# Where x is normalised in the front stage of a two-level expert kernel, and which engine copies u out of PSUM

## The chip, the cores and the metric

The kernel runs on one core of a Trainium2 chip. The metric is the device time of one execution in microseconds (us). Engines: TensorE (PE in the profile; its weight loads are PEld), VectorE (DVE), ScalarE (ACT), GpSimd (POOL) and SyncE (SP), which here only issues DMAs.

## The reference

The kernel has a graph layer and two levels of experts. Only the graph layer's input side is touched here:

```python
# x: (2048, 256), adj: (2048, 2048), W: (256, 256), all float32
xn = (x - mean(x)) / sqrt(var(x) + 1e-5)          # by rows
dis = (adj.sum(axis=1) + 1e-8) ** -0.5
x1 = x + (dis[:, None] * adj * dis[None, :]) @ xn @ W.T + b
...                                               # routing and two expert levels on x1
```

## The kernel before

The rows of x and adj are cut into 16 blocks of 128. The front stage brings in one block after the other. It computes u = xn @ W.T for each block, and it turns every 128x128 piece of adj around (rows to columns) and stores it as two half-precision parts, hi and lo. The graph product that follows needs u and the parts of all blocks, so it starts when the front stage is over.

The order on each engine is written out by hand: each engine runs its own `block_step(r, o)` for r from -2 to 15, called by `in_blocks`. Steps -2 to 3 and 12 to 15 are written out in the program, steps 4 to 11 are a hardware loop over four steps at a time. Only semaphores tie the engines together. A step works on three blocks:

- **Block r+2** comes in. VectorE takes the statistics of x (L1076 to L1080), GpSimd makes the reciprocal root (`rstd`, L862), VectorE normalises x into `xn` (L1093), and ScalarE sums the rows of adj (`deg`, L982). In the profile x and xn are both called `yout`, adj is `stage` or `U` (four buffers in turn).
- **Block r+1** is prepared. VectorE turns deg into the scale `rdeg` (L1083 to L1087), GpSimd scales the whole adj block with it (L867, 128x2048) and makes `dis` (L868). TensorE transposes xn into the PSUM tile `PX` (L1307), ScalarE copies that to `xT` (L971), TensorE multiplies it by W.T into the PSUM tile `Y` (L1317), and ScalarE copies this u into a part of `R` (L975).
- **Block r** is turned around in four quarters q of 128x512: TensorE transposes into `Z` (L1323), ScalarE copies hi to `R` (L978), VectorE subtracts hi from Z and stores lo (L1096). A quarter of Z is written again when the lo of the block before is done.

SyncE issues for each block the load of x (L747), which waits until the xn of two blocks earlier is made, and behind it in its queue the load of adj (L750), which waits until the adj of four blocks earlier is transposed. Among its first loads SyncE also issues four stores of zeros and four of numbers into the `arena` (L763, L764).

Of the kernel before, what the change touches and what calls it, by code (L numbers as in the profile page):

```python
# [14 lines left out]
ALU = mybir.AluOpType  # L15
ACT = mybir.ActivationFunctionType
AX = mybir.AxisListType

P = 128
# [3 lines left out]
def bass_gnn_moe(nc, x, adj, gnn_W, gnn_b, Wr0, W1_0, b1_0, W2_0, b2_0, Wr1, W1_1, b1_1, W2_1, b2_1, out):  # L23
# [4 lines left out]
    KD = D // P  # L28
# [25 lines left out]
    with ctx:  # L54
        def sb(name, shape, dt=F32):
            return ctx.enter_context(nc.sbuf_tensor(name, shape, dt))

        def ps(name, shape, dt=F32):
            return ctx.enter_context(nc.psum_tensor(name, shape, dt))

        def sem(name):
            return ctx.enter_context(nc.semaphore(name))
# [24 lines left out]
        u_all = R[:, (NSLOT - 1) * WSLOT:NSLOT * WSLOT].bitcast(F32).rearrange("p (j d) -> p j d", j=NB)  # L87
# [4 lines left out]
        wgT = xr[:, KD:2 * KD, :]  # L92
        xT = sb("xT", [P, 2, 2 * KD, TP], F16)
        xrT = xT[:, 0, :, :].rearrange("p a t -> p (a t)").bitcast(F32).rearrange("p (k t) -> p k t", k=KD * 2)
        yout = sb("yout", [P, 2, S, D])
        xin, xn = yout[:, 0, :, :], yout[:, 1, :, :]
# [4 lines left out]
        ident = sb("ident", [P, P])  # L101
# [33 lines left out]
        mv = sb("mv", [P, 2, 2])  # L135
        rstd = sb("rstd", [P, 2])
# [36 lines left out]
        Y = Y2[:, :, 0:D]  # L173
        PT = ps("PT", [P, 2 * KD, 2, P], F16)
        PM = PT[:, :, :, :].rearrange("p a b t -> p (a b t)").bitcast(F32)
        PX = ps("PX", [P, 2 * KD, P])
# [19 lines left out]
        rstd_made = sem("rstd_made")  # L196
        xn_made = sem("xn_made")
        xn_transposed = sem("xn_transposed")
        xn_copied = sem("xn_copied")
        u_summed = sem("u_summed")  # L200
        u_copied = sem("u_copied")
# [80 lines left out]
        def some(n):  # L282

            return not isinstance(n, int) or n > 0

        def ring(n, h, parts=2):

            return (n - h) * (16 // parts) + 16

        def at(start, n):  # L290
            return bass.ds(start, n) if not isinstance(start, int) else slice(start, start + n)
# [408 lines left out]
        def inside(r):  # L700
            return not isinstance(r, int) or 0 <= r < NB

        def in_blocks(eng, step):


            for r in range(-2, 4):
                step(r, r % 4)
            with eng.Fori(1, NB // 4 - 1) as i:
                for o in range(4):
                    step(i * 4 + o, o)  # L710
            for r in range(NB - 4, NB):
                step(r, r % 4)
# [241 lines left out]
        def _(act):  # L954
# [9 lines left out]

            def block_step(r, o):
                h = (o + 1) % 2
                if inside(r + 1):
                    act.wait_ge(xn_transposed, r + 2)
                    if some(r):
                        act.wait_ge(u_summed, r)  # L970
                    act.activation(xrT[:, 2 * h:2 * h + 2, :], PX[:, 0:KD, :], ACT.Copy).then_inc(xn_copied, 1)  # L971
                for q in range(4):
                    if q == 2 and inside(r + 1):
                        act.wait_ge(u_summed, r + 2)
                        act.activation(u_all[:, at(r + 1, 1), :].rearrange("p a d -> p (a d)"), Y[:, h, :], ACT.Copy).then_inc(u_copied, 1)  # L975
                    if inside(r):
                        act.wait_ge(adj_transposed, r * 4 + q + 1)
                        act.activation(R[:, at(r * ATB + q * 4 * P, 4 * P)], Zq[:, q, :], ACT.Copy).then_inc(adj_hi, 1)  # L978
                if inside(r + 2):
                    rows_in = adj_in[(o + 2) % 4]  # L980
                    act.wait_ge(adj_loaded[(o + 2) % 4], ring(r + 2, (o + 2) % 4, 4))
                    act.activation(rows_in, rows_in, ACT.Copy, accum_out=deg[:, at(r + 2, 1)]).then_inc(deg_made, 1)  # L982

            in_blocks(act, block_step)
            for l in range(2):
                act.wait_ge(b1_transposed, 2)
# [77 lines left out]
        def _(dve):  # L1064
# [7 lines left out]
            def block_step(r, o):  # L1072
                h = o % 2
                if inside(r + 2):
                    dve.wait_ge(x_loaded[h], ring(r + 2, h))
                    dve.bn_stats(stat[:, h, :], xin[:, h, :])  # L1076
                    dve.drain()
                    dve.bn_aggr(mv[:, h, :], stat[:, h, :])
                    dve.drain()
                    dve.tensor_scalar(vare[:, h:h + 1], mv[:, h, 1:2], EPS_LN, None, ALU.add).then_inc(var_made, 1)  # L1080
                if inside(r + 1):
                    dve.wait_ge(deg_made, r + 2)
                    dve.tensor_scalar(degE[:, at(r + 1, 1)], deg[:, at(r + 1, 1)], EPS_DEG, None, ALU.add)  # L1083
                    dve.drain()
                    dve.tensor_scalar(pdeg[:, at(r + 1, 1)].bitcast(I32), degE[:, at(r + 1, 1)].bitcast(I32), EXPONENT, None, ALU.bitwise_and)
                    dve.drain()
                    dve.reciprocal(rdeg[:, 1 - h:2 - h], pdeg[:, at(r + 1, 1)]).then_inc(deg_rounded, 1)  # L1087
                for q in range(4):
                    if q == 1 and inside(r + 2):
                        dve.wait_ge(rstd_made, r + 3)  # L1090
                        if some(r + 1):
                            dve.wait_ge(xn_transposed, r + 1)
                        dve.tensor_scalar(xn[:, h, :], xin[:, h, :], mv[:, h, 0:1], rstd[:, h:h + 1], ALU.subtract, ALU.mult).then_inc(xn_made, 1)  # L1093
                    if inside(r):
                        dve.wait_ge(adj_hi, r * 4 + q + 1)
                        dve.tensor_tensor(R[:, at(r * ATB + (NB * P + q * 4 * P), 4 * P)], Zq[:, q, :],  # L1096
                                          R[:, at(r * ATB + q * 4 * P, 4 * P)], ALU.subtract).then_inc(adj_lo, 1)

            in_blocks(dve, block_step)


# [186 lines left out]
        def _(pe):  # L1288
# [4 lines left out]
            for k in range(KD):  # L1293
                for m in range(KD):
                    ins = pe.transpose(Zq[:, k, m * P:(m + 1) * P], wg_nat[:, m, k * P:(k + 1) * P], ident[:, :])
# [3 lines left out]

            def block_step(r, o):  # L1300
                h = (o + 1) % 2
                if inside(r + 1):
                    pe.wait_ge(xn_made, r + 2)
                    if some(r + 1):
                        pe.wait_ge(xn_copied, r + 1)
                    for k in range(KD):
                        ins = pe.transpose(PX[:, k, :], xn[:, h, k * P:(k + 1) * P], ident[:, :])  # L1307
                    ins.then_inc(xn_transposed, 1)
                if inside(r):
                    pe.wait_ge(adj_scaled, r + 1)  # L1310
                for q in range(4):
                    if q == 2 and inside(r + 1):
                        pe.wait_ge(xn_copied, r + 2)
                        if some(r):
                            pe.wait_ge(u_copied, r)
                        for k in range(KD):
                            ins = pe.matmul(Y[:, h, :], xrT[:, 2 * h + k, :], wgT[:, k, :], start=(k == 0), stop=(k == KD - 1))  # L1317
                        ins.then_inc(u_summed, 1)
                    if inside(r):
                        if some(r * 4 + q - 3):  # L1320
                            pe.wait_ge(adj_lo, r * 4 + q - 3)
                        for j in range(4 * q, 4 * q + 4):
                            ins = pe.transpose(Zq[:, q, (j % 4) * P:(j % 4 + 1) * P], adj_in[o][:, j * P:(j + 1) * P], ident[:, :])  # L1323
                        ins.then_inc(adj_transposed, 1)

            in_blocks(pe, block_step)
            pe.wait_ge(small_loaded, 64)
            for l in range(2):
# [149 lines left out]
            for c in range(NB):  # L1478
                g, b = c // GB, c % GB
                if g >= 2:  # L1480
                    pe.wait_ge(out_made, (g - 1) * GB)
                pe.matmul(corr_at(c), cT_all[CW * b:CW * (b + 1), g * P:(g + 1) * P], CB[CW * b:CW * (b + 1), :],
                          start=True, stop=True).then_inc(corr_made, 1)
# [26 lines left out]
```

## Time and profile before

| | us |
|---|---|
| time before, median of 3 runs | 865.05 (860.99 to 867.36) |
| profiled execution, its own time | 861.48 |
| its span | 859.7 |
| VectorE busy in the span | 511.7 (60%) |
| ScalarE busy | 439.7 (51%) |
| GpSimd busy | 268.5 (31%) |
| TensorE busy | 691.2 (80%) |

The span goes from the first to the last instruction. Lines L.. are those of the kernel before. "Busy" is a sum over the whole span, and the stages differ: the front stage is the first 100 us, and which engine is full there is not to be seen from these shares. In rows of the timeline the first number is the start, the second the time of the instruction, or from the first start to the last end where several are merged (x3); a bracket gives the idle time before it and what ended that.

### The profile page before, as it was taken

How to read it: one execution, taken by the hardware profiler on the slowest of the kernel's cores; microseconds unless marked ns; L12 is line 12 of the kernel's file. 1: busy time of each engine (PE TensorE's matmuls, PEld its weight loads, DVE VectorE, ACT ScalarE, POOL GpSimd, SP SyncE). 2: the span in 40 equal slices, each digit the busy share in tenths (PEclk: the TensorE clock that was granted, in tenths of full speed). 3: DMA queues.
4: the chain of work that ended last, by engine and by line, in shares of the span. 5: the costliest groups of instructions: out<-in, count | busy, mean ns of one | idle time of the engine just before them, and what ended most of it. 6: DMA issues, size and time to landing. Idle time of an engine off the chain costs nothing. (4 is left out here: it accounts for less than half of the span.)

```text
span 859.7 us, 21087 instructions
## 1 busy us (share of the span) xinstructions
PE 691.2 (80%) x5784; PEld 594.9 (69%) x5785; DVE 511.7 (60%) x1263; ACT 439.7 (51%) x740; POOL 268.5 (31%) x429
## 2 busy tenths in 40 slices
PE   5667599869508999999999586149999999999951
PEld 3556388758506888888888455148888888888840
DVE  4899846565473677776555378627774444444418
ACT  5888625324334788886444032148875444444510
POOL 4555311345450232223222125701332223222210
PEclk9998899879657999999999755579999999999985
DMA  8766154444233354442210512464522212112426
GB/s 273 231 220 211 34 154 138 122 148 133 105 111 89 104 146 148 144 146 55 57 50 26 182 63 74 156 178 130 146 64 51 49 49 55 49 49 49 136 86 234
DMA packets 107391, 99.88 MB, mean 116 GB/s; under 512 B 67009, under 2 KB 93058, under 8 KB 105090
## 3 DMA queue, kind: packets, MB, share of 16 engines
q1 hardware_dynamic: 97618, 75.45, 30.4%
q0 software_dynamic: 7296, 19.97, 6.5%
q10 hardware_dynamic: 2416, 3.70, 1.5%
q8 instruction: 32, 0.52, 0.3%
q14 instruction: 29, 0.24, 0.1%
HBM read 60.25 MB, written 30.47 MB: 106 GB/s over the span
## 5 line engine op out<-in xcount | busy, mean ns | idle before, releaser
L1029 ACT ACTIVATE U<-Z,tprm 128x256 f32<-128x256 f32 x352 | 178.4, 557 | 197.0 <-PE Z L1406 151.6
L1404 PE MATMUL Z<-xT,R 128*128 128x256 f16 x704 | 193.8, 275 | 41.1 <-DMA xT<-arena 39.7
L1215 DVE TENSOR_TENSOR rows<-U 128x512 f16<-128x512 f32 x176 | 122.0, 693 | 122.1 <-ACT U L1035 118.8
L1418 PE MATMUL Y<-R,U 128*128 x704 | 191.9, 273 | 2.3 <-DVE yout L1190 2.3
L1405 PE MATMUL Z<-xT,R 128*128 128x256 f16 x704 | 193.7, 275 | 0.0
L1406 PE MATMUL Z<-xT,R 128*128 128x256 f16 x704 | 193.7, 275 | 0.0
L1419 PE MATMUL Y<-R,U 128*128 x704 | 191.9, 273 | 0.0
L1420 PE MATMUL Y<-R,rows 128*128 x704 | 191.9, 273 | 0.0
L919 POOL DMA_INDIRECT ys<-yout,yid x88 | 86.1, 978 | 330.8 <-DVE yout L1190 301.0
L1404 PEld LDWEIGHTS Z<-xT,R 128*128 x704 | 70.2, 100 | 53.8 <-issue 44.7
L1348 PE MATMUL Y<-U,R 128*128 128x256 f16 x256 | 73.4, 287 | 3.8 <-DVE U L1134 3.8
L1418 PEld LDWEIGHTS Y<-R,U 128*128 128x128 f16 x704 | 68.9, 98 | 10.9 <-issue 2.9
L1406 PEld LDWEIGHTS Z<-xT,R 128*128 x704 | 69.5, 99 | 8.9
L1405 PEld LDWEIGHTS Z<-xT,R 128*128 x704 | 69.5, 99 | 8.0
L1419 PEld LDWEIGHTS Y<-R,U 128*128 128x128 f16 x704 | 68.9, 98 | 8.0
L1420 PEld LDWEIGHTS Y<-R,rows 128*128 128x128 f16 x704 | 68.9, 98 | 7.9
L1349 PE MATMUL Y<-U,R 128*128 128x256 f16 x256 | 73.5, 287 | 0.0
L1350 PE MATMUL Y<-U,R 128*128 128x256 f16 x256 | 73.1, 286 | 0.0
L1213 DVE CAST U<-U 128x512 f16<-128x512 f32 x88 | 37.7, 428 | 43.2 <-ACT U L1029 43.0
L373 DVE SCALAR_TENSOR_TENSOR R<-stage,wscl,R 128x2048 f32 (+1 forms) x24 | 56.1, 2349 | 10.1 <-ACT R L366 9.9
L587 POOL DMA_INDIRECT arena<-rows,slot x40 | 45.4, 1136 | 51.2 <-DVE rows L578 38.7
L457 ACT ACTIVATE xT<-PX 128x256 f32<-128x256 f32 x32 | 12.2, 381 | 93.5 <-PE PX L449 93.5
(225 smaller groups left out, 1088.4 us busy)
## 6 DMA issues: line engine op xcount, KB each, us to landing
stage<-in_L_ffn_W_dram SPq DMA_DIRECT2D x24, 1024.0 KB, 5.9
stage<-in_adj_dram SPq DMA_DIRECT2D x8, 1024.0 KB, 5.9
U<-in_adj_dram SPq DMA_DIRECT2D x8, 1024.0 KB, 5.6
R<-ys SPq DMA_DIRECT2D x16, 512.0 KB, 6.8
yout<-in_x_dram SPq DMA_DIRECT2D x32, 128.0 KB, 2.3
pad_rows<-zeros SPq DMA_DIRECT2D x8, 256.0 KB, 5.1
x_dram<-yout SPq DMA_DIRECT2D x16, 128.0 KB, 2.2
R<-x_dram SPq DMA_DIRECT2D x1, 2048.0 KB, 10.1
```

The lines of the kernel that those rows point to most:

```text
L919: pool.indirect_dma_start(ys[l], bass.IndirectOffsetOnAxis(ap=yid[:, h, i:i + 1], axis=0), yout[:, h, i, :], None).then_inc(y_sent[h], 16)
L1029: act.activation(hid[:, c, :], Z[:, c, :], ACT.Relu, bias=tprm[:, h, 2 + c:3 + c], scale=tprm[:, h, 0:1]).then_inc(hid_made, 1)
L1215: dve.tensor_tensor(hid_lo[:, h, 2 * q:2 * q + 2, :], hid[:, 2 * q:2 * q + 2, :], hid_hi[:, h, 2 * q:2 * q + 2, :], ALU.subtract).then_inc ...
L1348: pe.matmul(Y[:, b % 2, :], hi, v[:, j, 0, :], start=(j == 0), stop=False)
L1349: pe.matmul(Y[:, b % 2, :], hi, v[:, j, 1, :], start=False, stop=False)
L1350: ins = pe.matmul(Y[:, b % 2, :], lo, v[:, j, 0, :], start=False, stop=(j == NB - 1))
L1404: pe.matmul(Z[:, c, :], hi, xT[:, h, k, :], start=(k == 0), stop=False)
L1405: pe.matmul(Z[:, c, :], hi, xT[:, h, KD + k, :], start=False, stop=False)
L1406: ins = pe.matmul(Z[:, c, :], lo, xT[:, h, k, :], start=False, stop=(k == KD - 1))
L1418: pe.matmul(Y[:, i, :], hid_hi[:, h, c, block], hi, start=(c == 0), stop=False)
L1419: pe.matmul(Y[:, i, :], hid_hi[:, h, c, block], lo, start=False, stop=False)
L1420: ins = pe.matmul(Y[:, i, :], hid_lo[:, h, c, block], hi, start=False, stop=(c == FC - 1))
```

## The change

The normalisation of x moves on VectorE from between quarters 0 and 1 of the step to the step's end. On TensorE the transposes of xn move from the head of the step to between quarters 1 and 2, and the u matmul from there to the step's end. ScalarE's copy of the transposed xn moves to the same place, and its copy of u is dropped. VectorE copies u instead, one step later: in step r it copies the u of block r, between quarters 0 and 1, where the normalisation stood.

```diff
 ScalarE
-                if inside(r + 1):
-                    act.wait_ge(xn_transposed, r + 2)
...
-                    act.activation(xrT[:, 2 * h:2 * h + 2, :], PX[:, 0:KD, :], ACT.Copy).then_inc(xn_copied, 1)
                 for q in range(4):
                     if q == 2 and inside(r + 1):
-                        act.wait_ge(u_summed, r + 2)
-                        act.activation(u_all[:, at(r + 1, 1), :].rearrange("p a d -> p (a d)"), Y[:, h, :], ACT.Copy).then_inc(u_copied, 1)
+                        act.wait_ge(xn_transposed, r + 2)
...
+                        act.activation(xrT[:, 2 * h:2 * h + 2, :], PX[:, 0:KD, :], ACT.Copy).then_inc(xn_copied, 1)
 VectorE
                 for q in range(4):
-                    if q == 1 and inside(r + 2):
-                        dve.wait_ge(rstd_made, r + 3)
...
-                        dve.tensor_scalar(xn[:, h, :], xin[:, h, :], mv[:, h, 0:1], rstd[:, h:h + 1], ALU.subtract, ALU.mult).then_inc(xn_made, 1)
+                    if q == 1 and inside(r):
+                        dve.wait_ge(u_summed, r + 1)
+                        dve.tensor_copy(u_all[:, at(r, 1), :].rearrange("p a d -> p (a d)"), Y[:, h, :]).then_inc(u_copied, 1)
...
+                if inside(r + 2):
+                    dve.wait_ge(rstd_made, r + 3)
...
+                    dve.tensor_scalar(xn[:, h, :], xin[:, h, :], mv[:, h, 0:1], rstd[:, h:h + 1], ALU.subtract, ALU.mult).then_inc(xn_made, 1)
```

VectorE in step 2 of the kernel before (`yout<-yout` is the normalisation of block 4, `R<-Z,R` the lo of block 2, `degE`, `pdeg` and `rdeg` belong to block 3):

```order
L1076 BN_STATS stat<-yout 128x6 [waits x_loaded0]
L1078 BN_AGGR mv<-stat 128x2
L1080 TENSOR_SCALAR vare<-mv 128x1
L1083 TENSOR_SCALAR degE<-deg 128x1 [waits deg_made]
L1085 TENSOR_SCALAR pdeg<-degE 128x1
L1087 RECIPROCAL rdeg<-pdeg 128x1
L1096 TENSOR_TENSOR R<-Z,R 128x512 [waits adj_hi]
L1093 TENSOR_SCALAR yout<-yout,mv,rstd 128x256 [waits xn_transposed,rstd_made]
L1096 TENSOR_TENSOR R<-Z,R 128x512 [waits adj_hi] x3
```

The same step of the changed kernel (`R<-Y` is the copy of the u of block 2):

```order
L1073 BN_STATS stat<-yout 128x6 [waits x_loaded0]
L1075 BN_AGGR mv<-stat 128x2
L1077 TENSOR_SCALAR vare<-mv 128x1
L1080 TENSOR_SCALAR degE<-deg 128x1 [waits deg_made]
L1082 TENSOR_SCALAR pdeg<-degE 128x1
L1084 RECIPROCAL rdeg<-pdeg 128x1
L1091 TENSOR_TENSOR R<-Z,R 128x512 [waits adj_hi]
L1088 COPY R<-Y 128x256 [waits u_summed]
L1091 TENSOR_TENSOR R<-Z,R 128x512 [waits adj_hi] x3
L1097 TENSOR_SCALAR yout<-yout,mv,rstd 128x256 [waits xn_transposed,rstd_made]
```

The step holds one instruction more, the copy of u stands where the normalisation stood, and the normalisation is last.

TensorE in step 2 of the kernel before and at the head of step 3 (`PX<-ident,yout` are the transposes of xn, `Z<-ident,U` those of two quarters of adj, `Y<-xr,xT` the u matmul):

```order
L1307 MATMUL PX<-ident,yout 128x128 x2
L1323 MATMUL Z<-ident,U 128x128 x8
L1317 MATMUL Y<-xr,xT 128x256 x2
L1323 MATMUL Z<-ident,U 128x128 x8
L1307 MATMUL PX<-ident,yout 128x128 x2
```

The same place of the changed kernel:

```order
L1316 MATMUL Z<-ident,U 128x128 x8
L1310 MATMUL PX<-ident,yout 128x128 x2
L1316 MATMUL Z<-ident,U 128x128 x8
L1323 MATMUL Y<-xr,xT 128x256 x2
L1316 MATMUL Z<-ident,U 128x128 x8
```

The first two quarters of adj no longer stand behind the wait for xn; the last two do.

## Rows read from the trace of the kernel before

**Rows 1.** Window: PE, PEld, DVE, ACT, POOL busy; granted clock, DMA share, GB/s

```profile
60.00:80.00 20.00, 13.80 (x83) 11.22 (x80) 18.15 (x43) 17.03 (x33) 10.50 (x11) 0.91 0.65 223
```

**Rows 2.** Timeline of VectorE's step 7 (inside the loop), with the other engines

```profile
55.12 0.41 DVE L1076 BATCH_NORM_STATS2 stat<-yout 128x6 f32<-128x256 f32 x1
...
56.80 0.69 DVE L1096 TENSOR_TENSOR R<-Z,R 128x512 f32 x1
...
56.89 1.97 POOL L867 TENSOR_SCALAR stage<-stage,rdeg 128x2048 f32<-128x2048 f32 x1 [0.24 <-DVE rdeg L1087]
...
57.41 1.60 DVE L1093 TENSOR_SCALAR yout<-yout,mv,rstd 128x256 f32<-128x256 f32 x1
...
58.93 1.87 DVE L1096 TENSOR_TENSOR R<-Z,R 128x512 f32 x3
58.94 0.55 POOL L868 TENSOR_TENSOR dis<-degE,half 128x1 f32 x1
...
59.14 0.43 PE L1307 MATMUL PX<-ident,yout 128*128 128x128 f32 x2 [1.54 <-DVE yout L1093]
59.19 0.33 SPq L747 DMA_DIRECT2D yout<-in_x_dram  x1
...
59.41 1.04 PE L1323 MATMUL Z<-ident,stage 128*128 128x128 f32 x8
59.77 0.33 SPq L750 DMA_DIRECT2D U<-in_adj_dram  x1
...
60.72 0.41 DVE L1076 BATCH_NORM_STATS2 stat<-yout 128x6 f32<-128x256 f32 x1
```

**Rows 3.** The normalisation: all 16 (ns), one early, one of step 3 (written out)

```profile
L1093 DVE TENSOR_SCALAR yout<-yout,mv,rstd x16: 395/1596/1817, 5.7 to 90.5; 128x256 f32<-128x256 f32 x16
...
11.97 0.40 DVE L1093 TENSOR_SCALAR yout<-yout,mv,rstd 128x256 f32<-128x256 f32 x1
...
34.79 1.81 DVE L1093 TENSOR_SCALAR yout<-yout,mv,rstd 128x256 f32<-128x256 f32 x1
```

**Rows 4.** A later stage's normalisation beside a GpSimd sum

```profile
129.33 0.72 POOL L880 TENSOR_TENSOR xT<-yout,bB 128x256 f32<-128x256 f32 x1
...
129.40 0.81 DVE L1170 TENSOR_SCALAR xr<-yout,mv,rstd 128x256 f32<-128x256 f32 x1 [0.66 <-POOL rstd L886]
```

**Rows 5.** VectorE reading PSUM: all scalings of Y, one pair, all lo

```profile
L1190 DVE TENSOR_SCALAR yout<-Y,tgam x88: 473/480/486, 280.3 to 828.1; 128x256 f32<-128x256 f32 x88
...
301.36 0.88 DVE L1190 TENSOR_SCALAR yout<-Y,tgam 128x256 f32<-128x256 f32 x2 [0.35 <-PE Y L1420]
...
L1096 DVE TENSOR_TENSOR R<-Z,R x64: 671/675/693, 16.9 to 99.9; 128x512 f16<-128x512 f32 x32, 128x512 f32 x32
```

**Rows 6.** Timeline of ScalarE's step 8

```profile
60.15 0.39 ACT L971 ACTIVATE xT<-PX 128x256 f32<-128x256 f32 x1
...
61.88 0.39 ACT L975 ACTIVATE R<-Y 128x256 f32 x1 [0.37 <-PE Y L1317]
...
65.15 0.38 ACT L971 ACTIVATE xT<-PX 128x256 f32<-128x256 f32 x1
```

**Rows 7.** VectorE at the head of step 2 and at the stage's end

```profile
26.99 0.43 DVE L1076 BATCH_NORM_STATS2 stat<-yout 128x6 f32<-128x256 f32 x1 [0.59 <-DMA yout<-in_x_dram]
...
98.11 2.48 DVE L1096 TENSOR_TENSOR R<-Z,R 128x512 f16<-128x512 f32 x4 [0.71 <-ACT R L978]
```

**Rows 8.** Landing of all 16 adj loads, then of the x loads

```profile
DMA to landing us min/median/max: 4.7/5.6/9.6
...
DMA to landing us min/median/max: 2.0/2.1/7.0
```

**Rows 9.** The u matmul at high clock, and where the granted clock was low

```profile
60.59 1.13 PE L1317 MATMUL Y<-xr,xT 128*128 128x256 f32 x4
...
65.00:70.00 5.00, 4.38 (x21) 3.68 (x19) 4.54 (x11) 3.20 (x8) 2.56 (x3) 0.66 0.66 236
...
66.01 1.91 PE L1317 MATMUL Y<-xr,xT 128*128 128x256 f32 x4
```

More of the change, by code:

```diff
@@ L966, in block_step @@
                 h = (o + 1) % 2
-                if inside(r + 1):
-                    act.wait_ge(xn_transposed, r + 2)
-                    if some(r):
-                        act.wait_ge(u_summed, r)
-                    act.activation(xrT[:, 2 * h:2 * h + 2, :], PX[:, 0:KD, :], ACT.Copy).then_inc(xn_copied, 1)
                 for q in range(4):
                     if q == 2 and inside(r + 1):
-                        act.wait_ge(u_summed, r + 2)
-                        act.activation(u_all[:, at(r + 1, 1), :].rearrange("p a d -> p (a d)"), Y[:, h, :], ACT.Copy).then_inc(u_copied, 1)
+                        act.wait_ge(xn_transposed, r + 2)
+                        if some(r):
+                            act.wait_ge(u_summed, r)
+                        act.activation(xrT[:, 2 * h:2 * h + 2, :], PX[:, 0:KD, :], ACT.Copy).then_inc(xn_copied, 1)
                     if inside(r):
@@ L1088, in block_step @@
                 for q in range(4):
-                    if q == 1 and inside(r + 2):
-                        dve.wait_ge(rstd_made, r + 3)
-                        if some(r + 1):
-                            dve.wait_ge(xn_transposed, r + 1)
-                        dve.tensor_scalar(xn[:, h, :], xin[:, h, :], mv[:, h, 0:1], rstd[:, h:h + 1], ALU.subtract, ALU.mult).then_inc(xn_made, 1)
+                    if q == 1 and inside(r):
+                        dve.wait_ge(u_summed, r + 1)
+                        dve.tensor_copy(u_all[:, at(r, 1), :].rearrange("p a d -> p (a d)"), Y[:, h, :]).then_inc(u_copied, 1)
                     if inside(r):
@@ L1097, in block_step @@
                                           R[:, at(r * ATB + q * 4 * P, 4 * P)], ALU.subtract).then_inc(adj_lo, 1)
+                if inside(r + 2):
+                    dve.wait_ge(rstd_made, r + 3)
+                    if some(r + 1):
+                        dve.wait_ge(xn_transposed, r + 1)
+                    dve.tensor_scalar(xn[:, h, :], xin[:, h, :], mv[:, h, 0:1], rstd[:, h:h + 1], ALU.subtract, ALU.mult).then_inc(xn_made, 1)
             in_blocks(dve, block_step)
@@ L1301, in block_step @@
                 h = (o + 1) % 2
[L1302 to L1308, printed above, removed]
                 if inside(r):
@@ L1312, in block_step @@
                     if q == 2 and inside(r + 1):
-                        pe.wait_ge(xn_copied, r + 2)
-                        if some(r):
-                            pe.wait_ge(u_copied, r)
+                        pe.wait_ge(xn_made, r + 2)
+                        if some(r + 1):
+                            pe.wait_ge(xn_copied, r + 1)
                         for k in range(KD):
-                            ins = pe.matmul(Y[:, h, :], xrT[:, 2 * h + k, :], wgT[:, k, :], start=(k == 0), stop=(k == KD - 1))
-                        ins.then_inc(u_summed, 1)
+                            ins = pe.transpose(PX[:, k, :], xn[:, h, k * P:(k + 1) * P], ident[:, :])
+                        ins.then_inc(xn_transposed, 1)
                     if inside(r):
@@ L1324, in block_step @@
                         ins.then_inc(adj_transposed, 1)
+                if inside(r + 1):
+                    pe.wait_ge(xn_copied, r + 2)
+                    if some(r):
+                        pe.wait_ge(u_copied, r)
+                    for k in range(KD):
+                        ins = pe.matmul(Y[:, h, :], xrT[:, 2 * h + k, :], wgT[:, k, :], start=(k == 0), stop=(k == KD - 1))
+                    ins.then_inc(u_summed, 1)
             in_blocks(pe, block_step)
```

## The prediction

> **What bounds the kernel now.** The change touches only the first 100 us, so I read that stage alone, first by windows, then one step in the timeline. The window [rows 1] shows VectorE busy for 18.15 of 20 us, ScalarE for 17.03, TensorE and GpSimd far less, and the DMA engines at 0.65: VectorE is full, for the little it is not busy are the gaps of its short dependent instructions. The timeline of step 7 [rows 2] says the same: from one statistics instruction (55.12) to the next (60.72) it takes 5.60 us, and none of VectorE's instructions in between has a bracket, so none waits for another engine. What waits is the others: TensorE 1.54 us for xn [rows 2], ScalarE 0.37 us for u [rows 6].
>
> In this full step one instruction is out of proportion. The normalisation of a 128x256 block takes 1.60 us [rows 2], and 0.40 where it runs early in the kernel [rows 3]. It starts 0.52 us after GpSimd's scaling of the adj block (56.89, 1.97 us) and ends at 59.01, 0.15 us after that scaling's end at 58.86. The same pair of operations in a later stage gives the same picture [rows 4]: GpSimd ends at 130.05, the normalisation, 0.81 us long, at 130.21. So the normalisation is held until GpSimd is done. All but the first two of the 16 are: the shortest takes 395 ns, the median 1596 [rows 3]. The lo subtraction, which starts 0.09 us before the same scaling and runs into it, is not: all 64 of them take 671 to 693 ns [rows 5].
>
> **What the change removes.** It takes the normalisation away from that place. VectorE's instructions follow each other a little before the one ahead has ended: the first lo would end at 57.49, the normalisation starts at 57.41, so 0.08 us less than the duration is what an instruction costs in the queue. Held, the normalisation costs 58.93 - 57.41 = 1.52 us of the step; not held, 0.40 - 0.08 = 0.32. In the steps that are written out it starts earlier and is held longer, 1.81 - 0.08 = 1.73 us [rows 3].
>
> At its new place it stands behind three more lo. GpSimd's next instruction there, dis, runs from 58.94 to 59.49, which is 4.37 us after the step's start [rows 2]. The normalisation would now start at 1.68 (first lo) + 0.61 + 0.40 (copy of u, below) + 3 x 0.60 = 4.49 us after it; 0.61 is 57.41 - 56.80, and 0.60 is the distance of the lo, (1.87 - 0.675) / 2 [rows 2, 5]. So GpSimd has just finished. In a written-out step it may catch the last 0.1 us of dis; a held one ends 0.15 us after GpSimd, which is no later than its own 0.40 us would have ended. I cost this at nothing.
>
> **What it adds.** One copy of u per step on VectorE, PSUM to SBUF, 128x256. No such copy is in the trace. The nearest row is the scaling of Y by a column, same shape, same direction: 480 ns, and two in a row take 0.88 us, so the second costs 0.40 [rows 5]. Half a lo (0.60 for 512 columns) gives 0.30 as the lower end. The upper end is that the copy, standing where the normalisation stood, is held as that was, 1.52. I take 0.40, because all other rows that read PSUM, the 64 lo that run into the scaling among them, never show a hold.
>
> **The sum.** A loop step becomes shorter by 1.52 - 0.32 - 0.40 = 0.80 us, to 4.80, a written-out one by 1.73 - 0.72 = 1.01. Which steps count: step 2 starts at 26.99 after a wait of 0.59 us for the load of x [rows 7], so whatever steps 0 and 1 gain is waited away there. Steps 2 to 13 hold a normalisation, eight of them in the loop and four written out: 8 x 0.80 + 4 x 1.01 = 10.4 us. Against it stand two small things. At the stage's end the copy of u of block 15 comes between lo that follow ScalarE's hi closely (one wait of 0.71 us, then four lo in 2.48) [rows 7]: up to 0.40 lost. And the x load for step 2 waits for an xn that is now made later in step 0, by three lo and a copy less the hold: between 0 and 1.0 us, of which I take 0.3, since this load lands late for another reason, 7.0 us against a median of 2.1 [rows 8], behind the stores of zeros. Sum: 10.4 - 0.4 - 0.3 = 9.7 us. On the profiled execution that is 861.48 - 9.7 = 851.8; this one lies 3.6 us under the median of 865.05, so on the median's scale it is **855.4**.
>
> **What becomes late next.** I follow each engine at a step of 4.80 us.
> - ScalarE needs 65.15 - 60.15 = 5.00 us now [rows 6], of which the copy of u (0.39) and the wait ahead of it (0.37) go: 4.24.
> - TensorE has 2 x 1.04 + 0.43 + 1.13 = 3.64 us of work [rows 2, 9] and starts when GpSimd has scaled, 58.86 - 55.12 = 3.74 us after VectorE's step began. It reaches the transposes of xn 1.04 us later, at 4.8, when xn ends (4.49 + 0.40). Behind that wait are queued half of the adj transposes and the u matmul. The third hi is then done some 1.8 us later, at 6.7; VectorE needs it for the third lo at 4.80 + 1.68 + 0.61 + 0.40 + 0.60 = 8.1. There are 1.4 us to spare.
> - The new wait on VectorE is the one for u, with three lo and the normalisation queued behind it. That u is multiplied at the end of TensorE's step, near 3.74 + 3.64 + 0.5 = 7.9, and is copied in the step after, at 2 x 4.80 + 2.3 = 11.9. It never waits.
> - SyncE's x load waits for xn, which now ends at 4.89 instead of 3.89 us after the step's start, and the adj load is queued behind it, 0.76 us after xn. It lands 5.6 us later (median) [rows 8], at 11.3. The row sum two steps on begins near 2 x 4.80 + 2.4 = 12.0. That is 0.7 us to spare here, and the deg it makes has another 1.2 us before VectorE asks for it. The cover of 4 us that this load had before is nearly gone.
>
> **The rivals.**
> 1. *A later engine takes part of the gain* (chance 0.17). TensorE's granted clock is 0.91 over the window [rows 1], but 0.66 in one of 5 us, and there the u matmul takes 1.91 us instead of 1.13 [rows 9]. A whole step at the lower of its levels (1.2 instead of 2.4 GHz) would be 3.64 x 1.91 / 1.13 = 6.2 us, more than the new 4.80, less than the 1.4 us to spare once, but not twice in a row. With dips that last two steps, four times, 1.2 us each, and an adj load late by as much now and then, 4 to 6 us of the gain are left: about 860.
> 2. *The loads become the bound* (0.10). If they land in 9.6 us, the longest seen [rows 8], the ring xn, load, row sum (2.1 us with its read), scale takes (4.9 + 0.76 + 9.6 + 2.1 - 0.9) / 3 = 5.5 us per step: 1 us is gained, about 864. Against it: the long ones lie at the start, with the stores, and the bytes per step stay the same at a DMA share of 0.65 [rows 1]. Up to 7 us the ring is 4.6, under the new step.
> 3. *The copy of u is held in place of the normalisation* (0.08). It is a one-source operation at the same place, 0.52 us into GpSimd's scaling. A loop step would be 5.60 + 0.32 = 5.92 us, twelve steps 3.8 us longer, and the copy in step 14, the two small losses above and their like add 1.2: some 870, slower than before by 0.6%. It turns into a loss from the point where the copy costs over 1.2 us. The Trainium skill (SBUF — State Buffer, "Who interferes with whom") counts copies among the operations that can take the port pair shared with GpSimd, and says the later one then stands still until the other is done. The same skill (VectorE: DVE Perf Modes, "Mode 2×_2P — use both read ports for one tensor") keeps the mode that takes it for operands in SBUF; by that the copy is free, by the first sentence alone it is this rival. No row here shows a PSUM copy under the scaling.
>
> **How the numbers follow.** The forecast, VectorE's step at 4.7 to 4.95 us and 7 to 11 us gained, has a chance of 0.65: 854 to 858. The predicted time is its 855.4. The range leaves out rivals 2 and 3 and reaches to rival 1, and below to 11 us gained at the lower half of the three runs (860.99 to 867.36): 851.8 to 862.5. About 1%, 8.65 us, is what a measurement of this kernel can tell from no change, and the forecast lies only a little beyond it: of its 0.65 some 0.5 is beyond, the rest with rivals 1 and 2 and most of 3 within. Faster by over 1%: 0.51, within: 0.44, slower by over 1%: 0.05.
>
> **What would show it.** In the profile after: the normalisation at 0.40 us in all 16, the copy of u at 0.4 to 0.5, from one statistics instruction to the next 4.8 us in the loop, VectorE still without brackets, and the last lo near 91 us in place of 100.6 (98.11 + 2.48). A copy of u near 1.6 us is rival 3; a bracket at degE that names ScalarE's row sum, with a wait of the row sum for a DMA, is rival 2; brackets at the lo that name ScalarE's hi, in windows of a low granted clock, are rival 1. The forecast is also wrong if the 9.7 us arrive at the stage's end and are waited away in the graph product; I know of no transfer there that starts before the front stage ends.

## The result and the profile after

The changed kernel takes 856.05 us (median of 14 runs, 853.10 to 859.97); the kernel before took 866.77 on the same chip (14 runs, 860.99 to 869.10). The ratio is 0.9882, with an interval of 0.9864 to 0.9901: about 10 us faster. A ratio leaves out runs that lie over 1.5% above the fastest run of their kernel, which touches only one kernel below, the one with the normalisation moved alone. The predicted 855.4 lies 0.7 us below the measured median.

The profiled execution took 853.51 us (span 851.7), 8.0 us less than that of before (861.48). The first view is VectorE's groups of the front stage: the normalisation (L1097), the copy of u (L1088) and the lo (L1091), each with its least, median and longest time in ns.

```profile
L1097 DVE TENSOR_SCALAR yout<-yout,mv,rstd x16: 395/404/411, 5.7 to 84.5; 128x256 f32<-128x256 f32 x16
L1088 DVE COPY R<-Y x16: 412/415/416, 16.2 to 89.6; 128x256 f32<-128x256 f32 x8, 128x256 f32 x8
L1091 DVE TENSOR_TENSOR R<-Z,R x64: 671/681/693, 15.6 to 91.1; 128x512 f16<-128x512 f32 x32, 128x512 f32 x32
```

No normalisation is held any more: the longest takes 411 ns, where the median was 1596 [rows 3]. No copy of u is held either, although it starts, as the normalisation did, about half a microsecond into GpSimd's scaling. One step in the loop shows it:

```profile
47.15 0.42 DVE L1073 BATCH_NORM_STATS2 stat<-yout 128x6 f32<-128x256 f32 x1
...
48.92 1.97 POOL L867 TENSOR_SCALAR U<-U,rdeg 128x2048 f32<-128x2048 f32 x1 [0.23 <-DVE rdeg L1084]
...
49.44 0.41 DVE L1088 COPY R<-Y 128x256 f32 x1
...
49.72 1.91 ACT L979 ACTIVATE stage<-stage 128x2048 f32<-128x2048 f32 x1 [0.32 <-DMA stage<-in_adj_dram]
...
49.77 1.88 DVE L1091 TENSOR_TENSOR R<-Z,R 128x512 f32 x3
...
50.97 0.55 POOL L868 TENSOR_TENSOR dis<-degE,half 128x1 f32 x1
51.56 0.40 DVE L1097 TENSOR_SCALAR yout<-yout,mv,rstd 128x256 f32<-128x256 f32 x1
...
51.88 0.42 DVE L1073 BATCH_NORM_STATS2 stat<-yout 128x6 f32<-128x256 f32 x1
```

The step takes 51.88 - 47.15 = 4.73 us, in place of 5.60 [rows 2]. The scaling runs from 48.92 to 50.89. The copy of u lies inside that stretch and ends at 49.85; the held normalisation ended only 0.15 us after the scaling. The normalisation stands at the end and starts at 51.56, just after dis (51.52). VectorE has no bracket in this step. ScalarE's row sum (L979) now waits 0.32 us for the adj load, the first sign of the shorter cover, and nobody waits for it here.

The windows show the same by engine (PE, PEld, DVE, ACT, POOL busy; granted clock, DMA share, GB/s):

```profile
30.00:35.00 5.00, 3.26 (x16) 3.26 (x17) 4.70 (x15) 3.47 (x5) 3.66 (x4) 0.50 0.28 108
...
40.00:60.00 20.00, 14.15 (x92) 10.80 (x90) 17.80 (x51) 18.25 (x31) 12.93 (x13) 1.00 0.72 244
60.00:80.00 20.00, 13.51 (x91) 10.69 (x92) 18.21 (x51) 17.98 (x30) 13.25 (x14) 1.00 0.72 247
```

VectorE is as busy as before [rows 1], ScalarE is now about as busy, and the DMA share rose from 0.65 to 0.72, as the same bytes pass in a shorter time. The granted clock is 1.00, where it was 0.91.

Where the stage begins and ends, and where steps are longer (timeline of VectorE: step 2, two lo of step 3, degE of step 4, pdeg of step 7, degE of step 14 and the last three lo; and TensorE's first transposes of step 2):

```profile
27.69 0.43 DVE L1073 BATCH_NORM_STATS2 stat<-yout 128x6 f32<-128x256 f32 x1 [4.42 <-DMA yout<-in_x_dram]
...
31.74 1.54 PE L1316 MATMUL Z<-ident,U 128*128 128x128 f32 x6 [5.62 <-POOL U L867]
...
35.65 0.69 DVE L1091 TENSOR_TENSOR R<-Z,R 128x512 f16<-128x512 f32 x1 [0.21 <-ACT R L975]
...
36.51 0.69 DVE L1091 TENSOR_TENSOR R<-Z,R 128x512 f16<-128x512 f32 x1 [0.16 <-ACT R L975]
...
38.53 0.15 DVE L1080 TENSOR_SCALAR degE<-deg  x1 [0.19 <-ACT stage L979]
...
53.45 0.15 DVE L1082 TENSOR_SCALAR pdeg<-degE  x1 [0.51 <-issue]
...
84.83 0.15 DVE L1080 TENSOR_SCALAR degE<-deg 128x1 f32<-128x1 f32 x1
...
89.91 1.88 DVE L1091 TENSOR_TENSOR R<-Z,R 128x512 f16<-128x512 f32 x3
```

Step 2 starts 0.70 us later than before (27.69 against 26.99 [rows 7]), behind a wait for x of 4.42 us in place of 0.59. The last lo ends at 91.79, before it was 100.59: 8.8 us earlier. What comes after took 759.9 us, before 759.1, so 8.0 remain in the span.

### The profile page after: what moved, and what is told of

Same layout as the page of the kernel before. It is cut to its first block and busy times, and to the rows that moved or that the text cites. A ratio compares the mean times of both kernels' runs of the same rounds, so it can differ in the third digit from the quotient of the medians.

```text
span 851.7 us, 21089 instructions
## 1 busy us (share of the span) xinstructions
PE 686.1 (81%) x5784; PEld 590.3 (69%) x5785; DVE 500.1 (59%) x1279; ACT 432.9 (51%) x724; POOL 266.0 (31%) x429
## 3 DMA queue, kind: packets, MB, share of 16 engines
q0 software_dynamic: 7296, 19.97, 6.5%
```

## The experiments

Two theories were to be told apart, and beside them a side question. **Theory:** VectorE bounds the loop; the gain is the hold that the normalisation loses, less the slot that the copy of u takes, and a copy out of PSUM is not held by GpSimd. **Rivals:** the gain comes from ScalarE, which was relieved of a copy; or from the new place of the normalisation alone; or the copy of u is held like any other. The side question was what the wait of 4.42 us at the head costs.

### u copied by ScalarE in the new order

```diff
 ScalarE, on the kernel after
                 for q in range(4):
+                    if q == 1 and inside(r):
+                        act.wait_ge(u_summed, r + 1)
+                        act.activation(u_all[:, at(r, 1), :]..., Y[:, 1 - h, :], ACT.Copy).then_inc(u_copied, 1)
 VectorE
-                    if q == 1 and inside(r):
-                        dve.wait_ge(u_summed, r + 1)
-                        dve.tensor_copy(u_all[:, at(r, 1), :]..., Y[:, h, :]).then_inc(u_copied, 1)
```

> The changed kernel, but ScalarE copies u (of block r in step r, between quarters 0 and 1). Theory (the normalisation is no longer held by GpSimd's scaling, and VectorE is the bound): the normalisation stays at 0.40 us; VectorE loses 0.33 us per step (4.73 to 4.40), ScalarE gains 0.41 (4.24 to 4.65) and becomes the bound; a step of 4.4 to 4.7, 0.3 to 3 us faster than the changed kernel, 11 to 14 us faster than before. Rival (the gain comes from ScalarE's lighter load): the gain goes, within 3 us of before.

Measured: 849.4 us, ratio to the kernel before 0.9842 (0.9823 to 0.986). The window, and one step of VectorE with ScalarE's copy in it:

```profile
40.00:60.00 20.00, 15.07 (x104) 12.09 (x102) 17.70 (x53) 20.00 (x40) 14.13 (x14) 1.00 0.79 254
...
57.56 0.42 DVE L1076 BATCH_NORM_STATS2 stat<-yout 128x6 f32<-128x256 f32 x1
...
58.29 0.61 ACT L970 ACTIVATE R<-Y 128x256 f32 x1
...
61.96 0.42 DVE L1076 BATCH_NORM_STATS2 stat<-yout 128x6 f32<-128x256 f32 x1
```

The step is 4.40 us, 0.33 shorter than with the copy on VectorE, and 0.33 is the copy's slot (49.77 - 49.44 above). None of VectorE's instructions in the window has a bracket. So VectorE sets the step of the change; in this kernel ScalarE is busy for all 20.00 us too, and whether it would allow a shorter step is not shown. Relieving ScalarE was no source of the gain: the change is 0.4% slower than this kernel.

### Only the copy of u moved to VectorE

```diff
 on the kernel before; ScalarE
-                    if q == 2 and inside(r + 1):
-                        act.wait_ge(u_summed, r + 2)
-                        act.activation(u_all[:, at(r + 1, 1), :]..., Y[:, h, :], ACT.Copy).then_inc(u_copied, 1)
 VectorE
+                    if q == 1 and inside(r):
+                        dve.wait_ge(u_summed, r + 1)
+                        dve.tensor_copy(u_all[:, at(r, 1), :]..., Y[:, h, :]).then_inc(u_copied, 1)
                     if q == 1 and inside(r + 2):
```

> The kernel before with one part of the change: VectorE copies u (of block r in step r, ahead of the normalisation, which stays where it is). Theory: the copy costs nothing of its own in the hold it shares, or at most 0.33 us per step, as the normalisation behind it is held until GpSimd is done in any case; step 5.60 to 5.93, between equal and 5 us slower than before. Rival (ScalarE's load): ScalarE's step falls to 4.24 and the kernel is 5 us or more faster.

Measured: 864.43 us, ratio 1.0017 (1.0003 to 1.003). The groups, and one step of 5.59 us:

```profile
L1088 DVE COPY R<-Y x16: 411/414/415, 15.3 to 98.5; 128x256 f32<-128x256 f32 x8, 128x256 f32 x8
...
L1093 DVE TENSOR_SCALAR yout<-yout,mv,rstd x16: 395/1268/1489, 5.8 to 90.2; 128x256 f32<-128x256 f32 x16
...
48.42 0.41 DVE L1073 BATCH_NORM_STATS2 stat<-yout 128x6 f32<-128x256 f32 x1
...
51.03 1.27 DVE L1093 TENSOR_SCALAR yout<-yout,mv,rstd 128x256 f32<-128x256 f32 x1
...
54.01 0.41 DVE L1073 BATCH_NORM_STATS2 stat<-yout 128x6 f32<-128x256 f32 x1
```

In most steps the copy costs nothing here, because the normalisation behind it is held that much less: its median fell by 0.33 us, from 1596 to 1268 ns. Steps 7 and 11 alone are longer, by 0.36 and 0.14 us. With ScalarE relieved and the hold left, nothing is gained. The first rival falls.

### Only the normalisation moved to the end of VectorE's step

```diff
 on the kernel before; VectorE
                 for q in range(4):
-                    if q == 1 and inside(r + 2):
...
                     if inside(r):
...
+                if inside(r + 2):
...
+                    dve.tensor_scalar(xn[:, h, :], xin[:, h, :], mv[:, h, 0:1], rstd[:, h:h + 1], ALU.subtract, ALU.mult).then_inc(xn_made, 1)
```

> The kernel before with one part of the change: the normalisation at the end of VectorE's step, TensorE and ScalarE as before. Theory: the normalisation falls to 0.40 us, but TensorE stands at the head of its step for it, and the third hi of the step waits behind transposes of xn, two quarters, the u matmul and its copy; VectorE waits for hi at the third lo; step 5.1 to 5.3, 3 to 6 us faster than before, half of the whole change. If the hold were all and the order of the others nothing: step 4.40, 13 us faster. If the hold were nothing: within 1 us of before or slower.

Measured: slower, ratio 1.0065 (1.0033 to 1.0097); the 11 times go from 864.48 to 878.7, and the profiled execution took 875.13. The size that the theory gave is wrong here. One step and the window:

```profile
51.37 0.42 DVE L1076 BATCH_NORM_STATS2 stat<-yout 128x6 f32<-128x256 f32 x1
51.51 0.44 PE L1307 MATMUL PX<-ident,yout 128*128 128x128 f32 x2 [2.13 <-DVE yout L1097]
...
53.16 1.92 PE L1317 MATMUL Y<-xr,xT 128*128 128x256 f32 x4
...
55.22 0.38 ACT L975 ACTIVATE R<-Y 128x256 f32 x1 [1.13 <-PE Y L1317]
...
56.70 1.29 DVE L1091 TENSOR_TENSOR R<-Z,R 128x512 f32 x2 [1.75 <-ACT R L978]
57.91 0.40 DVE L1097 TENSOR_SCALAR yout<-yout,mv,rstd 128x256 f32<-128x256 f32 x1
58.23 0.42 DVE L1076 BATCH_NORM_STATS2 stat<-yout 128x6 f32<-128x256 f32 x1
...
40.00:60.00 20.00, 13.61 (x66) 11.57 (x65) 12.08 (x33) 14.23 (x24) 8.67 (x10) 0.76 0.49 172
```

The normalisation takes 0.40 us, so it is not held, and the step is longer nonetheless, 6.86 us. The transposes of xn still stand at the head of TensorE's step, so TensorE waits 2.13 us for the later xn. Its granted clock is 0.76 over the window, and the u matmul takes 1.92 us, as it did in the low stretches of before [rows 9]. Then the wait passes on: ScalarE waits 1.13 us for u, VectorE 1.75 us for ScalarE's third hi, and the next xn is later again. This trace is of one of the longer executions: twelve steps that are 1.27 us longer than the 5.59 of before make 15 us, so in the four executions of 864 to 866 us the steps must have been shorter. No trace shows those.

### The same with TensorE kept busy

```diff
 TensorE, on the kernel of the experiment ahead
+                if inside(r):
+                    for j in range(12):
+                        pe.transpose(PM[:, 256:256 + P], ident[:, :], ident[:, :])
```

> The kernel with the normalisation last and nothing else changed (6.86 us per step, u matmul at 1.92 us), with 12 transposes of the identity into an unused part of PSUM at the end of each step on TensorE, where it waited 2.13 us for xn; their result is not used. Theory (TensorE waits longer for xn, its granted clock falls, and the slower transposes and u matmul make hi late): the granted clock in the loop rises from 0.76 to about 1.0, the u matmul goes to 1.13 us, the step to 5.3 to 5.6, at or up to 4 us under the kernel before. Rival (the order alone, not the clock): the step stays at 6.5 us or more.

Measured: 857.49 us, ratio 0.9931 (0.9903 to 0.9959). TensorE was given twelve unused transposes more per step, and the kernel became faster, by more than was expected.

```profile
55.46 0.42 DVE L1076 BATCH_NORM_STATS2 stat<-yout 128x6 f32<-128x256 f32 x1
...
56.82 1.03 PE L1317 MATMUL Y<-xr,xT 128*128 128x256 f32 x4
...
57.46 1.29 DVE L1091 TENSOR_TENSOR R<-Z,R 128x512 f32 x2 [0.39 <-ACT R L978]
...
59.19 1.29 DVE L1091 TENSOR_TENSOR R<-Z,R 128x512 f32 x2 [0.45 <-ACT R L978]
...
60.72 0.42 DVE L1076 BATCH_NORM_STATS2 stat<-yout 128x6 f32<-128x256 f32 x1
...
40.00:60.00 20.00, 17.40 (x136) 15.89 (x136) 15.35 (x43) 18.33 (x33) 12.31 (x12) 1.00 0.66 229
```

The granted clock is 1.00, the u matmul takes 1.03 us, and the step is 5.26 us (others 5.18). So of the 6.86 us some 1.6 came with the low clock. VectorE still waits for ScalarE's hi twice, 0.39 and 0.45 us; without these 0.84 us the step would be 4.42, about the 4.40 of the new order without a copy on VectorE (the first experiment). That is the price of the old order on TensorE and ScalarE at the high clock. The move of the normalisation is thus where the gain comes from, but by itself it loses; the new order on the other two engines is what lets it be had.

### A second copy out of PSUM, and the same copy out of SBUF

Both kernels are the one after with one copy more per step ahead of the copy of u, in steps 0 to 13. They differ in the source, and in one wait of the second ahead of its first step, until `bB` is filled (its line is left out below); by step 2, which starts at 26.97 in the first and at 26.41 in the second, nothing is left of that wait.

```diff
 VectorE, first kernel
                         dve.wait_ge(u_summed, r + 1)
+                        if not isinstance(r, int) or r < NB - 2:
+                            dve.tensor_copy(xb[:, 1, :], Y[:, h, :])
 VectorE, second kernel
+                            dve.tensor_copy(xb[:, 1, :], bB[:, :])
```

> The changed kernel with one more copy per step on VectorE (steps 0 to 13), PSUM to SBUF, 128x256, just ahead of the copy of u; it reads the same Y and its result is not used. Theory (a copy out of PSUM is not held by GpSimd's scaling): it takes 0.41 us each, 0.33 more per step, some 4 us slower than the changed kernel. Rival (any copy started inside the scaling is held): 1.5 us each, 15 us or more slower.

> The changed kernel with the same extra copy at the same place, but out of SBUF instead of PSUM (its result is not used). Theory (an operation with its one source in SBUF is held until GpSimd's scaling ends, as the normalisation was): about 1.6 us each in steps of the loop, ending 0.15 us after the scaling; a step of 6.2 us; 15 to 20 us slower than the changed kernel, slower than before. Rival (the hold belongs to the normalisation alone, for instance to its column operands): 0.4 us each, 4 us slower than the changed kernel, as with the PSUM copy.

Measured: 856.71 us for the copy out of PSUM, ratio to the kernel before 0.9923 (0.9907 to 0.9938), and 871.14 for the one out of SBUF, 1.0093 (1.0079 to 1.0108). The copies out of PSUM, as a group:

```profile
L1089 DVE COPY xT<-Y x14: 414/415/416, 16.3 to 84.7; 128x256 f32<-128x256 f32 x14
```

The copies out of SBUF, and one of them in the timeline:

```profile
L1090 DVE COPY xT<-bB x14: 918/1600/1810, 15.8 to 97.1; 128x256 f32<-128x256 f32 x14
...
59.61 1.97 POOL L867 TENSOR_SCALAR stage<-stage,rdeg 128x2048 f32<-128x2048 f32 x1 [0.23 <-DVE rdeg L1085]
...
60.13 1.60 DVE L1090 COPY xT<-bB 128x256 f32<-128x256 f32 x1
```

With the source in PSUM each of the 14 takes 0.415 us, and the step is 5.07 us (47.09 to 52.16), 0.34 more than after. With the source in SBUF the copy ends at 61.73, 0.15 us after the scaling (61.58), as the normalisation did, and the step is 6.25 us (57.84 to 64.09): 1.52 more, just what the prediction gave for a held instruction. This settles the third rival of the prediction: same instruction, same shape, same place, and the source decides.

The Trainium skill (VectorE: DVE Perf Modes, "Mode 2×_2P — use both read ports for one tensor") keeps the mode that uses both ports for operands in SBUF, and with it the trace agrees: 0.415 us out of PSUM, 1.60 out of SBUF. The Trainium skill (SBUF — State Buffer, "Who interferes with whom") says that a copy can contend for the port pair shared with GpSimd when its operands meet the conditions of that mode; of the two copies here only the one out of SBUF was held.

### The hold, by a shorter scaling

```diff
 GpSimd, on the kernel before
+                    rows_in = rows_in[:, 0:UNIT // 2]
                     pool.tensor_scalar(rows_in, rows_in, rdeg[:, h:h + 1], 4096.0, ALU.mult, ALU.mult).then_inc(adj_scaled, 1)
```

> The kernel before with GpSimd scaling only the first 1024 of the 2048 columns of each adj block (the second half is left unscaled, so the output changes). Theory: the normalisation ends 0.15 us after GpSimd whatever GpSimd takes; the scaling takes 1.0 instead of 1.97 us, the normalisation 0.6 to 0.7 instead of 1.60, and the step falls from 5.59 to about 5.0, where ScalarE binds; some 6 us faster. Rival (the normalisation is slow there for a reason of its own): it stays at 1.5 us or more and the step at 5.6.

Measured: 855.88 us, ratio 0.9912 (0.988 to 0.9943). The group, and one step:

```profile
L1094 DVE TENSOR_SCALAR yout<-yout,mv,rstd x16: 395/726/960, 5.7 to 85.1; 128x256 f32<-128x256 f32 x16
...
56.12 1.99 PE L1318 MATMUL Y<-xr,xT 128*128 128x256 f32 x4 [1.60 <-ACT xT L972]
...
56.82 1.12 POOL L868 TENSOR_SCALAR stage<-stage,rdeg 128x1024 f32<-128x1024 f32 x1 [0.49 <-DVE rdeg L1088]
...
57.35 0.73 DVE L1094 TENSOR_SCALAR yout<-yout,mv,rstd 128x256 f32<-128x256 f32 x1
```

The scaling became 0.85 us shorter (1.97 to 1.12), the normalisation 0.87 at the median (1596 to 726 ns), and it still ends 0.14 us after GpSimd (58.08 against 57.94). VectorE's work is the same, so the long normalisation is a wait on GpSimd and not its own work. Most steps took 4.6 to 5.1 us. Two took 6.4 and 6.5: in the one shown the u matmul starts after a wait of 1.60 us and runs at the low clock.

### The stores of zeros behind the loads

```diff
 SyncE, on the kernel after
             for r in range(2, 4):
                 front(r, r)
+            with sp.Fori(1, NB // 4) as i:
+                for o in range(4):
+                    front(i * 4 + o, o)
             sp.wait_ge(consts_made, NCONST)
             for l in range(2):
...
-            with sp.Fori(1, NB // 4) as i:
-                for o in range(4):
-                    front(i * 4 + o, o)
```

> The changed kernel with SyncE's stores into the arena (zeros and numbers) issued behind the loads of all blocks instead of ahead of block 4. Theory (what steps 0 and 1 gain is waited away for the x load of block 4, 4.42 us in step 2, because it queues behind these stores): the wait falls to under 1.5 us, 3 to 4.5 us faster than the changed kernel. Rival (the loads of adj themselves fill the DMA engines then): the wait moves to a row sum or a later step, less than 1 us gained.

> The kernel before with the stores into the arena issued behind the loads of all blocks. Theory: VectorE waited only 0.59 us for that x load in step 2, so 0.5 to 1.5 us are gained, a third or less of what the same edit gives the changed kernel. Rival: the same gain in both.

Measured: 849.07 us on the kernel after, ratio to the kernel before 0.9854 (0.9835 to 0.9873); 861.86 on the kernel before, 0.9996 (0.9978 to 1.0013). On the kernel after, the start of step 2, a window, and a row sum:

```profile
23.55 0.42 DVE L1073 BATCH_NORM_STATS2 stat<-yout 128x6 f32<-128x256 f32 x1
...
30.00:35.00 5.00, 3.73 (x25) 3.00 (x24) 4.48 (x13) 4.62 (x9) 3.50 (x4) 1.00 0.85 256
...
36.83 1.91 ACT L979 ACTIVATE U<-U 128x2048 f32<-128x2048 f32 x1 [1.51 <-DMA U<-in_adj_dram]
```

The wait of 4.42 us is gone and the step starts 4.14 us earlier. At the end of the stage 3.3 us of that are left (VectorE's first instruction behind the stage is at 88.43, with the stores early at 91.71). The granted clock is 1.00 from 30 to 35 us, where it was 0.50, and step 3 takes 4.38 us in place of 4.95. In return the rival of this experiment came true in part: ScalarE's row sum waits 1.51 and later 1.10 us for an adj load, and degE waits 0.56 and 0.98 us for it, in steps 5 and 14. Of the time 4.6 us came off between the profiled executions (853.51 to 848.95), but only 0.28%, 2.4 us, by the two ratios, a little below what was expected; the intervals of the two ratios overlap, so this size is uncertain. On the kernel before, step 2 starts at 25.64, 1.35 us earlier and without a wait, yet no gain can be measured. So the stores held up the load of x in both kernels; it cost something only once VectorE was ready early.

### Both improvements together

This is the kernel after with the copy of u on ScalarE and with the stores behind the loads.

> The changed kernel with u copied by ScalarE and the arena stores behind the loads of all blocks. If the two gains are separate (VectorE's step 4.73 to 4.40; the wait of step 2 gone): 3.5 + 2.4 to 4.5 us faster than the changed kernel, ratio to the kernel before 0.978 to 0.981. If the loads of adj bind once the step is 4.4 us: no better than the copy by ScalarE alone, 0.984, with waits of the row sum for a DMA.

Measured: 846.53 us, ratio 0.9793 (0.9766 to 0.982), the fastest of all. Step 2 and one later step on VectorE:

```profile
23.12 0.42 DVE L1076 BATCH_NORM_STATS2 stat<-yout 128x6 f32<-128x256 f32 x1
...
49.64 0.42 DVE L1076 BATCH_NORM_STATS2 stat<-yout 128x6 f32<-128x256 f32 x1
...
54.07 0.42 DVE L1076 BATCH_NORM_STATS2 stat<-yout 128x6 f32<-128x256 f32 x1
```

By themselves the two edits lie 0.40% and 0.28% under the change, together 0.89%: neither gain is lost to the other. The step is 4.4 us and starts at 23.12.

## Why the prediction was right, and where its terms were off

- **The bound and the hold.** Right, and shown: the half scaling shortens the normalisation by as much as it shortens itself, and the second copy lengthens the step by its slot, so VectorE sets the step and GpSimd sets the hold. The price of a held instruction, 1.52 us, came back to the hundredth with the copy out of SBUF. One reading was loose: in [rows 4] GpSimd's operation is a sum, not the scaling, so it is not the same pair of operations; it ends 0.16 us ahead of the normalisation all the same.
- **The new place.** Right: all 16 normalisations take 395 to 411 ns, and one costs 0.32 us of the step (51.56 to 51.88).
- **The copy of u.** This term was mis-sized. I took 0.40 us, from the second of a pair of scalings [rows 5]; the copy occupies 0.33, nearer to the lower bound of 0.30 from half a lo. By that a step should be 0.07 us shorter than predicted, and it is: 4.73 in place of 4.80. The upper bound, a held copy, is excluded by 16 + 14 copies, none over 416 ns.
- **The sum over steps 2 to 13.** Predicted 10.4 us; by the right slot it would be 0.8 more, 11.2. Measured, from the start of step 2 to degE of step 14: 93.99 - 26.99 = 67.0 us before, 84.83 - 27.69 = 57.1 after, so 9.9. The 1.3 us that are missing went into steps that are longer than their best, in two ways. First, the load of adj for block 4 was late together with that of x: TensorE stood for 5.62 us in step 2, its granted clock was 0.50 from 30 to 35 us, and in step 3 the lo wait 0.21 and 0.16 us for ScalarE's hi. Step 3 takes 4.95 us where the last written-out ones take 4.38, and step 4, where degE waits 0.19 us for ScalarE's row sum, takes 4.97. With the stores behind the loads these two take 4.38 and 4.80. That is the first rival in small, set off by a late load. It was to leave 4 to 6 of the 9.7 us; here it takes 0.57 + 0.17 us. The later dips that it counted on did not come: the clock was 1.00 from 40 to 80 us. Second, steps 7 and 11 take 5.10 and 4.87 us, 0.37 and 0.14 over the others. There VectorE stands 0.51 and 0.28 us ahead of pdeg, and the profile names nothing that it waits for. The same two gaps stand in the kernel with only the copy of u moved and in the change with the stores late, and in no kernel in which ScalarE copies u; the kernel with the copy out of SBUF has the copy of u on VectorE and lacks them. The prediction had no term for them, and their cause stays open.
- **The head.** Mis-sized, and not for the reason that was priced. The 0.3 us stood for a load of x that is issued later, behind the later xn. In fact it was issued 0.94 us earlier (19.03 in place of 19.97) and landed 8.6 us later in place of 7.0 [rows 8], and step 2 starts 0.70 us later. That the stores delay this load, as the prediction said beside it, is shown: with them behind the loads the wait is gone. The 0.70 us are no size of the change, as the landing varies: in the kernels with a second copy and in the one with u on ScalarE, which have the new order and the stores early, step 2 starts at 26.97, 26.41 and 25.87. That the gain of steps 0 and 1 is waited away was right: VectorE was ready at 23.27, before at 26.40, and most of the wait of 4.42 us is that gain.
- **The tail.** 84.83 to 91.79 is 6.96 us, 93.99 to 100.59 was 6.60: 0.36 lost, 0.4 predicted.
- **The rest.** The kernel behind the front stage took 0.8 us more in the profiled execution after. That step, that nothing is gained or lost there, was off by this much. Runs of the same kernel differ by several microseconds, so I can't say whether it belongs to the change; it stays open.
- **The sum.** 9.9 - 0.7 - 0.4 = 8.8 us at the end of the stage against 9.7, and 8.0 in the span. By the ratio the gain is 1.18% of 866.77, 10.2 us. So part of the close hit is luck: the profiled pair shows less than was predicted, the medians show more.
- **The loads.** The second rival did not come true. The cover shrank as foretold: ScalarE's row sum waits four times for an adj load, where it waited once before. Three of the four lie at the head, up to step 2; the fourth is the 0.32 us in the step shown, and most of VectorE's loop steps stay at 4.72 to 4.76 us.

That the prediction left TensorE out of danger was right for the change as it is, but for a narrower reason than it gave. It reckoned the order of work on TensorE by spare time at the high clock and priced the clock as something that comes by itself. The normalisation moved alone, without and with the twelve transposes, shows that the order makes the clock: a wait of 2.13 us in each step went with a clock of 0.76, and in that execution a gain turned into a loss.

## What to carry to other kernels

An instruction that takes far longer at one place than at another, with no bracket ahead of it, may be waiting inside, as the normalisation did here: look which instruction of another engine ends just before it does, and move it behind that one. Here a copy out of PSUM could then fill the place, as it was not held where one out of SBUF was. When a producer is moved later, move its consumer on TensorE too, and read the granted clock of the stretch afterwards: a wait there can cost more than the move gained.

## What was not expected of the hardware

- A held instruction does not take its full time after the release. The normalisation, 0.40 us when alone, ended 0.14 or 0.15 us after GpSimd in all 14 held steps of before and in all 14 with half the scaling; the copy out of SBUF ended 0.14 to 0.16 us after it, 14 times.
- More work made a kernel faster: twelve unused transposes per step took the granted clock from 0.76 to 1.00, the u matmul from 1.92 to 1.03 us and the step from 6.86 to 5.2 us, in the executions that were profiled.
- ScalarE at 20.00 of 20 us busy did not lengthen VectorE's step: 4.40 us is what the prediction's 4.80 gives without its 0.40 for the copy. ScalarE's copy of u reads 0.61 us there, against 0.39 before [rows 6], yet its next instruction starts 0.27 us after the copy's start, so its records overlap and a full busy share is not all work.
